# Two-layer graph attention: layer 0's projected units written straight into the score blocks, and one of layer 1's three stack copies made by VectorE

**Trace summary.** How to read it: one execution, slowest core, us unless ns; L and a number is a source line. 1 busy time by engine, 2 the same in 40 slices (tenths; PEclk the granted TensorE clock), 3 DMA queues, 4 the chain that set the end, 5 groups by cost and what they waited for, 6 DMA issues and landing times.

```text
span 4896.1 us, 123624 instructions
## 1 busy us (share of the span) xinstructions
PE 4594.5 (94%) x44044; PEld 3926.1 (80%) x44044; DVE 3034.3 (62%) x5730; ACT 3026.1 (62%) x5863; POOL 1245.9 (25%) x1439
## 2 busy tenths in 40 slices
PE   2999999989999899999999999999999999999998
PEld 2888878878788787887878878788787887878877
DVE  2554866548664585645856468564685646856477
ACT  2653966539675495744957459573595736946378
POOL 1022420234202341034410334103431034301342
PEclk9999999999999999999999999999999999999999
DMA  8222131231402314023140231402414114142131
GB/s 295 59 116 75 55 100 31 115 93 37 108 28 110 97 40 105 23 110 97 41 103 23 110 99 42 106 19 110 105 36 107 63 65 113 33 105 93 40 105 57
DMA packets 138825, 400.02 MB, mean 82 GB/s; under 512 B 27904, under 2 KB 51072, under 8 KB 134656
## 3 DMA queue, kind: packets, MB, share of 16 engines
q1 hardware_dynamic: 116784, 338.70, 22.0%
q0 software_dynamic: 21456, 53.52, 4.7%
HBM read 236.01 MB, written 30.28 MB: 54 GB/s over the span
## 4 chain that ended last, share of the span: by engine, by line
issue 46%; PE 33%; POOL 8%; DMA 6%; SPq 5%; DVE 1%; ACT 1%; POOLq 0%; DVEq 0%; ACTq 0%
PE ps L1083 14%; PE ps L1066 8%; PE ps L1119 8%; SPq L376 4%; DMA arena<-stg 4%; POOL stat L457 2%; POOL O L699 1%; POOL X L695 1%; POOL O L683 1%; POOL stat L455 1%; DMA wv<-split_v 1%; PE ps L980 1%; PE ps L981 1%; PE ps L982 1%; DVE stg L499 1%
## 5 line engine op out<-in xcount | busy, mean ns | idle before, releaser
L931 DVE CUSTOM_DVE_ANT_0 T<-ps,A 128x1024 f32<-128x1024 f32 x1184 | 1446.3, 1223 | 652.1 <-PE ps L1052 482.2
L824 ACT ACTIVATE T<-T,nmax 128x1024 f32<-128x1024 f32 x1264 | 1470.0, 1163 | 23.0 <-DVE nmax L931 23.0
L1083 PE MATMUL ps<-ident,T 128*128 128x128 f32 x10112 | 1313.5, 274 | 2.0
L1083 PEld LDWEIGHTS ps<-ident,T 128*128 128x128 f32 x10112 | 1151.1, 140 | 201.0 <-issue 104.3
L812 ACT COPY PT<-ps 128x512 f32<-128x512 f32 x1280 | 747.7, 584 | 522.4 <-PE ps L1083 521.3
L1119 PE MATMUL ps<-PT,V 128*48 128x128 f32 (+1 forms) x20480 | 913.7, 275 | 5.2
L1119 PEld LDWEIGHTS ps<-PT,V 128*48 128x48 f32 (+1 forms) x20480 | 752.2, 115 | 116.3 <-issue 83.6
L1066 PE MATMUL ps<-arena 96*128 96x512 f32 x1536 | 555.4, 444 | 46.1 <-DVE O L499 23.9
L945 DVE COPY PT<-ps 128x512 f32<-128x512 f32 x768 | 526.7, 686 | 30.2 <-PE ps L1083 30.2
L1052 PE MATMUL ps<-arena 48*128 48x512 f32 x3072 | 427.1, 410 | 29.9 <-DMA arena<-stg 29.8
L528 DVE TENSOR_TENSOR hT<-V,hT 128x512 fp32r<-128x512 f32 x192 | 146.5, 766 | 494.3 <-ACT hT L855 494.3
(11 more groups left out here) (101 smaller groups left out, 6910.5 us busy)
## 6 DMA issues: line engine op xcount, KB each, us to landing
arena<-split_ff SPq DMA_DIRECT2D x96, 768.0 KB, 15.3
A<-in_adj SPq DMA_DIRECT2D x120, 512.0 KB, 3.6
wqk<-split_qk SPq DMA_DIRECT2D x100, 384.0 KB, 5.4
arena<-stg SPq DMA_DIRECT2D x200, 128.0 KB, 5.4
wv<-split_v SPq DMA_DIRECT2D x17, 1152.0 KB, 9.0
arena<-stg SPq DMA_DIRECT2D x304, 64.0 KB, 2.8
arena<-stg POOLq DMA_DIRECT2D x120, 128.0 KB, 5.0
X<-in_x SPq DMA_DIRECT2D x72, 192.0 KB, 4.1
```

Source lines behind the costliest of these rows:

```text
L824: nc.scalar.activation(t_slot(l, s), t_slot(l, s), ACT.Exp, bias=nmax[:, t, h:h + 1], scale=-1.0, accum_out=rsum[:, t, h:h + 1]).then_inc( ...
L931: nc.vector.tensor_tensor_reduce(t_slot(l, s).rearrange("p (a n) -> p a n", a=2), ps[:, 2 * (s % 2):2 * (s % 2) + 2, :], adj_rows(l, t).re ...
L1083: mm = pe.transpose(ps[:, t_bank(i, part), k * P:(k + 1) * P], t_slot(l, i)[:, kk * P:(kk + 1) * P], ident[:])
```

**Timings so far.**

| | before |
|---|---|
| median of 3 runs | 4903.62 us (4896.0 to 4911.52) |
| profiled execution: its own time | 4901.31 us |
| profiled execution: span | 4896.1 us |
| TensorE (PE) busy | 4594.5 us, 94% |
| VectorE (DVE) busy | 3034.3 us, 62% |
| ScalarE (ACT) busy | 3026.1 us, 62% |
| GpSimd (POOL) busy | 1245.9 us, 25% |
| mean granted TensorE clock | 0.987 of full speed |

**Task.**

```python
def layer0(x, adj):                        # 8 heads of 48
    q, k, v = heads(x @ wq + bq), heads(x @ wk + bk), heads(x @ wv + bv)
    a = softmax(q @ k.T * 48 ** -0.5 + adj)
    x = rmsnorm(x + merge(a @ v) @ wo + bo, alpha1, gamma1)
    return rmsnorm(x + silu(x @ w1 + b1) @ w2 + b2, alpha2, gamma2)

def layer1(x, adj):                        # 12 heads of 32
    s = q @ k.T / sqrt(32) + beta * adj    # q, k, v as above
    return merge(softmax(where(adj > 0, s, -9e15)) @ v)

x = layernorm(x + layer0(x, adj))
out = layernorm(x + layer1(x, adj))
```

**Change tried.** In layer 0 the columns of wq and wk are ordered so that a unit of 128 features holds two whole heads (48 rows from row 0 and 48 from row 64) and, in the 16 rows behind each, a third of one of the last two heads. The unit's hi and lo are written where the scores read them; DMA copies put together the last two heads alone. In layer 1 two of the three copies of each head's rows stay with the DMA queues and the third is a VectorE copy of 32 rows, four to a unit, behind the unit's lo part. One v unit moves behind the second set of transposes. The weights of the first two units of the next graph are asked for in the last tile of layer 1's attention, and wv is asked for ahead of the third and fourth unit's weights. Not shown: the biases are loaded in the new order by 12 transfers instead of 6, and layer 0's waits on copies in the attention are gone.

```diff
@@ -45,8 +45,8 @@
 QK = 2 * KT
-UNITS = ([("x", k, 0) for k in range(KT)] + [("qk", u, 0) for u in range(2)] + [("v", t, 0) for t in range(TPC - 1)]
-         + [("x", k, 1) for k in range(KT)] + [("qk", u, 1) for u in range(2)]
+UNITS = ([("x", k, 0) for k in range(KT)] + [("qk", u, 0) for u in range(2)] + [("v", t, 0) for t in range(2)]
+         + [("x", k, 1) for k in range(KT)] + [("v", 2, 0)] + [("qk", u, 1) for u in range(2)]
          + [("qk", 2, 0), ("qk", 2, 1), ("v", TPC - 1, 0)] + [("qk", u, c) for u in range(3, QK) for c in range(NC)]
          + [("v", t, 1) for t in range(TPC, QT)])
 PROJ = len(UNITS)
@@ -86,51 +86,55 @@
     return max((m for m in range(n) if bank_of(l, m) == bank), default=None)
...
-def stack_copies(layer, is_k, h):
-    if layer == 0:
-        half = 64 * (h % 2)
-        return [(0, 2, half), (1, 3, half)] if is_k else [(0, 0, half), (1, 1, half)]
-    return [(0, 1, 0), (0, 1, 32), (1, 1, 64)] if is_k else [(0, 0, 0), (1, 0, 32), (0, 0, 64)]
...
+def head_tile(h):
+    return h // (P // HD[1])
+EXTRA = HEADS[0] - 2
+TAIL = 64 - HD[0]
+def pair_col(is_k, part, pair):
+    return ((2 * is_k + part) * HEADS[0] // 2 + pair) * N
+def stack_col(is_k, h):
+    return (is_k * HEADS[1] + h) * N
+STACK_ROWS = (((0, 0), (1, 32)), ((0, 0), (1, 64)))
+SHIFTED_TO = (64, 32)
...
-COPIES = [(u, c) for c in range(NC) for u in range(2)] + [(u, 0) for u in range(2, QK)]
+COPIES = ([(u, 1) for u in range(QK)],
+          [(u, c) for c in range(NC) for u in range(2)] + [(u, 1) for u in range(2, QK)])
...
+def halved(layer, m):
+    return layer == 1 and m == 0
 def stack_dmas(layer, m, is_k):
-    out = []
-    for c in range(NC if m == 0 else 1):
-        for row, h, off, n in head_pieces(layer, m):
-            for part, blk, at in stack_copies(layer, is_k, h):
-                queue = int((len(out) + 1) * HELPED[0] // HELPED[1] > len(out) * HELPED[0] // HELPED[1])
-                out.append((row, n, part, blk, h, at + off, c, queue))
...
+    moves = []
+    for c in range(NC if halved(layer, m) else 1):
+        if layer == 0:
+            for half in range(2):
+                for part in range(2):
+                    moves.append((64 * half + HD[0], TAIL, part, pair_col(is_k, part, HEADS[0] // 2 - 1),
+                                  64 * half + TAIL * m, c))
+        else:
+            for j in range(P // HD[1]):
+                for part, row in STACK_ROWS[is_k]:
+                    moves.append((j * HD[1], HD[1], part, stack_col(is_k, m * (P // HD[1]) + j), row, c))
+    return [move + (int((i + 1) * HELPED[0] // HELPED[1] > i * HELPED[0] // HELPED[1]),) for i, move in enumerate(moves)]
 def stack_sem(layer, m, is_k):
@@ -318,6 +324,20 @@
                 return v.rearrange("p (k m c) -> p k m c", k=KT, m=KT)
             return v.rearrange("p (k n) -> p k n", k=KT)
+        def split_parts(i, part):
+            dst, src = split_view(i, part), raw_view(i)
+            if PIECES[i][3] != "pairs":
+                return [(dst, src)]
+            heads = raw[i % 3].rearrange("p (k n) -> p k n", k=KT)
+            out_ = []
+            for a in range(2):
+                pair = heads[:, :, 0:EXTRA * HD[0]].rearrange("p k (m a c) -> p a k m c", a=2, c=HD[0])[:, a]
+                tail = heads[:, :, (EXTRA + a) * HD[0]:(EXTRA + a + 1) * HD[0]].rearrange("p k (m c) -> p k m c", c=TAIL)
+                out_.append((dst[:, :, :, 64 * a:64 * a + HD[0]], pair))
+                out_.append((dst[:, :, :, 64 * a + HD[0]:64 * (a + 1)], tail))
+            return out_
         def all_split(q):
             return 16 * sum(piece_outs(j) for j in range(q, NP_, 3))
@@ -350,10 +370,17 @@
             eng.wait_ge(sem_, value)
             eng.sem_inc(waits_passed, 1)
-        def first_weights(sp, l):
-            for u in range(4):
-                sp.dma_start(f32(wqk[:, u, :]), d_qk[l, u // 2, u % 2]).then_inc(wqk_in[u], 16)
+        def unit_weights(sp, l, u):
+            sp.dma_start(f32(wqk[:, u % 4, :]), d_qk[l, u // 2, u % 2]).then_inc(wqk_in[u % 4], 16)
+        def first_weights(sp, l, units):
+            for u in units:
+                if u < 2:
+                    unit_weights(sp, l, u)
             sp.dma_start(f32(wv[:]).rearrange("p h k n -> p (h k n)"), d_v[l]).then_inc(wv_in, 16)
+            for u in units:
+                if u >= 2:
+                    unit_weights(sp, l, u)
         def store_and_next(sp, b, t):
@@ -367,14 +394,23 @@
             m, is_k = u // 2, u % 2
-            cols = slice(chunk * CH, (chunk + 1) * CH) if m == 0 else slice(0, N)
-            wait_alone(eng, proj_done, b * 2 * PROJ + l * PROJ + done("qk", u, chunk if m == 0 else 1))
-            for row, n, part, blk, h, at, c, queue in stack_dmas(l, m, is_k):
-                if queue == mine and (m > 0 or c == chunk):
-                    col = stack_col(l, blk, h)
-                    dst = arena[at:at + n, col + cols.start:col + cols.stop]
-                    eng.dma_start(f32(dst), f32(staging(l, u, part)[row:row + n, cols])
+            cols = slice(chunk * CH, (chunk + 1) * CH) if halved(l, m) else slice(0, N)
+            wait_alone(eng, proj_done, b * 2 * PROJ + l * PROJ + done("qk", u, chunk))
+            for row, n, part, col, at, c, queue in stack_dmas(l, m, is_k):
+                if queue == mine and (c == chunk or not halved(l, m)):
+                    eng.dma_start(f32(arena[at:at + n, col + cols.start:col + cols.stop]),
+                                  f32(staging(l, u, part)[row:row + n, cols])
                                   ).then_inc(stacked[queue][stack_sem(l, m, is_k)], 16)
+        def shift_unit(dve, b, u):
+            is_k, at = u % 2, SHIFTED_TO[u % 2]
+            dve.wait_ge(proj_done, b * 2 * PROJ + PROJ + done("qk", u, 1))
+            for j in range(P // HD[1]):
+                col = stack_col(is_k, u // 2 * (P // HD[1]) + j)
+                mm = dve.tensor_copy(arena[at:at + HD[1], col:col + N], f32(staging(1, u, 0)[j * HD[1]:(j + 1) * HD[1], :]))
+            mm.then_inc(shifted, 1)
         def wait_stacks(eng, b, l, m, is_k):
@@ -389,7 +425,9 @@
         def staging(l, u, part):
-            if (l, u) != (1, QK - 1):
+            if l == 0:
+                return arena[:, pair_col(u % 2, part, u // 2):pair_col(u % 2, part, u // 2) + N]
+            if u != QK - 1:
                 return stg[:, u % 2, part, :]
             return o_space(2 * part).bitcast(F32R)
@@ -601,15 +639,15 @@
                     if l == 1:
                         sp.wait_ge(ao_ready, b * QT + QT)
-                        first_weights(sp, l)
+                        first_weights(sp, l, range(4))
                         sp.wait_ge(x_ready, b * QT + QT)
                         sp.dma_start(adj_rows(l, 0), adj[b, 0:P, :]).then_inc(adj_in[0], 16)
-                    for u, c in COPIES:
+                    for u, c in COPIES[l]:
                         copy_stacks(sp, b, l, u, c, 0)
                         if u + 4 < QK and c == 1:
                             sp.wait_ge(proj_ready, b * 2 * PROJ + l * PROJ + done("qk", u, 1))
-                            sp.dma_start(f32(wqk[:, u, :]), d_qk[l, (u + 4) // 2, u % 2]).then_inc(wqk_in[u], 16)
+                            unit_weights(sp, l, u + 4)
                         if u == 3:
                             sp.dma_start(adj_rows(l, l), adj[b, l * P:(l + 1) * P, :]).then_inc(adj_in[l], 16)
@@ -632,9 +670,14 @@
                     else:
                         store_and_next(sp, b, QT - 3)
+                        wait_alone(sp, mask_ready, b * QT + QT)
+                        wait_alone(sp, sum_ready, b * NSTEP + NSTEP - HEADS[1])
+                        for u in range(2):
+                            unit_weights(sp, 0, u)
                         sp.wait_ge(sum_ready, b * NSTEP + NSTEP)
                         wait_alone(sp, pt_ready, b * 2 * NSTEP + 2 * NSTEP)
-                        first_weights(sp, 0)
+                        first_weights(sp, 0, range(2, 4))
                         for t in range(QT - 2, QT):
                             store_and_next(sp, b, t)
                         for t in range(QT):
@@ -765,12 +818,15 @@
                     nc.scalar.copy(xT[:, 0, i, sl], src).then_inc(proj_hi, 1)
                 else:
                     m, is_k = i // 2, i % 2
-                    if c == 0 and m > 0 and (l, i) != (1, QK - 1):
+                    if l == 1 and c == 0 and 0 < i // 2 and i != QK - 1:
                         wait_stacks(act, b, l, m - 1, is_k)
+                        act.wait_ge(shifted, b * QK + i - 1)
                     nc.scalar.activation(staging(l, i, 0)[:, sl], src, ACT.Identity,
                                          bias=bqk[:, l, is_k, m:m + 1]).then_inc(proj_hi, 1)
+            for q in range(3):
+                act.wait_ge(split_out[q], all_split(q))
             for n in range(KT):
                 hi_unit(0, 0, n)
@@ -869,9 +925,11 @@
             for i in range(NP_):
```

(92 more changed lines are left out.)

**Estimate beforehand.** TensorE sets the pace, so only its idle time, mostly where a layer's units are projected, can be won. 25 + 24 + 10 - 8 - 5 = 46 us of 4903.62 gives about 4857 us, range 4812 to 4898.

**Outcome.** The kernel now needs 1.7% less time.

| | before | after |
|---|---|---|
| median, timed side by side (4 runs each) | 4907.49 us (4896.0 to 4911.52) | 4821.86 us (4819.01 to 4824.44) |
| span of the profiled execution | 4896.1 us | 4818.2 us |
| PE busy / idle in the span | 4594.5 / 301.6 us | 4580.3 / 237.9 us |
| DVE busy | 3034.3 us | 3172.5 us |

The ratio is 0.9829, 95% interval 0.981 to 0.9848: 85.6 us faster at the medians, against 46 us forecast. The time lies inside the stated range, and almost twice the forecast gain came.

A forecast was written before the change was run, and what follows sets the result against it.

The forecast's parts named there:

- Layer 0's copies: Layer 0's scores wait 29.8 us for stack copies; only the last head pair still needs them: 25 us won.
- a longer prologue: Prologue's longer wait for all weight stores, together with the finer splits: 5 us lost.
- The v unit behind the second transposes: The moved v unit, 1.59 us, fills 16 waits for xT after the second transposes, 1.9 us each: 24 us won.
- Layer 1's copies: Layer 1's scores wait for copies and the last unit's lo part; a third fewer transfers may give 10 us.
- The charge of 1 us per graph: 24 added VectorE copies per batch mostly fit its idle time but precede the first score reductions: 8 us lost in all.
- The weights, left out of the sum: First weights asked for earlier may add a few us more, not counted in the forecast.
- The slower rival: VectorE copies take 1.2 us each, exceeding its idle time; each batch 10 us later: 4930 us; slower given 0.09.

The follow-up runs named there:

- the first two pairs: Moved v unit against its old place: with landing alone, 4836.78 against 4865.24 us; in the changed kernel with the weights' order put back, 4826.62 against 4847.49 us.

**Why the forecast had the direction and half of the gain.**

**Main cause.** The change took 63.7 us of TensorE's idle time away (301.6 us before, 237.9 us after in the profiled executions). Layer 0's projected units landing in the score blocks without copies is the largest part: with that alone the kernel took 4865.24 us, 44 us less than before, of the 86 us that the whole change won, and 33.9 us of the idle time were gone. The other three parts were each put back alone and beside others, in three pairs of kernels: the moved v unit was worth 28, 21 and 0 us, one of layer 1's copies on VectorE 12, 10 and 18 us, the earlier weights 5, 26 and 3 us. They do not add up; one reason is that the time of the same matmuls changed from kernel to kernel too.

**Layer 0's copies: forecast 25 us, less 5 us for a longer prologue; measured 44 us in all.** The mechanism was right and the size was off. The forecast took one wait, that of the scores for copies (29.8 us), and kept a rest of it. All of it went, and with it 4.2 us that were not counted because they do not name the copies: v units among the first scores waited for the staging's lo part. Layer 0's attention became 188.43 - 183.96 = 4.5 us shorter per graph; in the second graph TensorE's idle time in it fell from 3.34 to 0.37 us. The last head pair, which is still copied, never shows a wait. The prologue lost 7.4 us against 5 forecast, since the first xT is now written only when all split weights are stored: ScalarE waits 7.49 us for those stores. The other 10 us of the 44 are not idle time. Beside this kernel the one before ran at mean clocks with a median of 0.984, this one at 0.985 to 0.987 (median 0.9865); 0.0025 x 4870 us is about 12 us, an estimate.

**The v unit behind the second transposes: forecast 24 us, measured 28, 21 and 0 us.** The wait for xT outside the prologue fell from 31.0 to 10.2 us, and by 20 to 22 us in each pair. About 3 us of that came back as a wait of the transposes for x, and TensorE's idle time fell by 13.8, 17.1 and 17.6 us: the mechanism was right, the term somewhat too large. The times differ more, because the busy time of the same matmuls moved as well: with the moved unit it was 12.1 and 4.9 us less in the first two pairs, and 21.2 us more in the third, at a mean clock of 0.988 instead of 0.992. So neither the 28 nor the 0 us is the worth of the filled wait.

**Layer 1's copies: forecast 10 us won and 8 us charged; measured 10 to 18 us.** The price of one VectorE copy was right: four took 2.78 us, 0.70 us each, against 0.68 us forecast. The step that failed is the sum behind it. The forecast took the wait of layer 1's scores to be one for copies (22.2 us) and one for the last unit's lo part (23.9 us), and looked for the gain there. That wait did not shrink (46.1 us before, 45.9 us after), and all but 4 to 5 us of it is one for the lo part: in every graph, before and after, the first score starts 0.4 to 0.5 us behind the last unit's lo part. The gain is in the length of the stretch ahead of it: with the VectorE copies layer 1's projections are 1.8 to 2.7 us shorter per graph (43.41 against 41.15 us in one pair), and TensorE's waits there for the fifth and sixth unit's weights (8.6 us before) and for the staging's lo part (7.9 us before) are gone in all four kernels that have these copies. A third fewer transfers let the last staging slot be written 5.1 us earlier in the second graph, and the VectorE copies that stand before the last unit give 2.9 us of that back. The charge of 1 us per graph was too small and the gain of about 1.3 us far too small.

Two prices of these copies were on no list: the program ends about 5 us later behind its last matmul with the VectorE copies than without them, and without the earlier weights the wait for wv grows (2.5 to 6.1 us and 3.1 to 12.5 us). TensorE's whole idle time fell by 10.7 and 0.8 us in two pairs and rose by 2.5 us in the third; the same matmuls took 5.2, 11.1 and 18.3 us less, and with it the kernels came out 12, 10 and 18 us faster.

**The weights, left out of the sum.** The waits for wqk and wv (8.6 and 6.5 us) are gone. Asking earlier took 15.2, 14.7 and 5.3 us of idle time away in three pairs and was worth 5, 26 and 3 us; in the second of these, with the v unit in its old place, the busy time fell by 18.8 us as well. The wait for wqk went for another reason: the weights of the fifth and sixth unit stand in the sync queue behind the copies, of which there are now fewer.

**What no term held: the clock.** TensorE's busy time fell by 14.2 us for the same matmuls. In 14 runs of the kernel before the mean granted clock was 0.980 to 0.988, with a median of 0.9835, and in 4 runs of the changed one 0.988 to 0.989. (0.988 - 0.9835) x 4860 us is about 22 us, which is roughly the difference between the 86 us timed and the 63.7 us of idle time. The direction of the forecast is owed to its mechanisms; the clock's share of the gain has no term in it, and for the forecast that share is luck.

**The slower rival** needed VectorE copies of 1.2 us. They took 0.70 us; VectorE's busy time in layer 1's projections rose from 21.20 to 35.09 us, in a stretch of 40.89 us.

**Open.** Why the placement of one v unit changes how often the clock falls is not shown. In both kernels TensorE idled 1.36 us ahead of the second graph's projections; in one the clock fell behind it (mean 0.91 over 20 us), in the other it stayed at 1.00. Nor is it shown why the end of the program is longer with the VectorE copies. The earlier weights were not run with neither the v unit nor the copies beside them.

**What to carry to other kernels.**

A wait list names what landed last, not all that a buffer holds up: when copies from a staging slot go, look also for the waits of whoever writes the slot next, and for the loads that stand behind those copies in the same queue. Price an added pass by where it stands in the chain that frees the next slot, not by whether it fits into the engine's idle time. Whatever one edit seems to be worth, much or nothing, split it into TensorE's idle time and the busy time of the same matmuls before judging its mechanism, and undo it a second time beside another edit.

**What the runs showed of the hardware.**

- A VectorE copy between SBUF tiles of 32x1024 float32, written as float32r to other partitions, took 0.70 us (2.78 us for four), as long as the copy of half as many columns, 128x512, out of PSUM (0.686 us). The Trainium skill ("VectorE: DVE Perf Modes", "The perf-mode tier table" and its part "Why PSUM operands drop a tier") lists float32 copies at twice the rate when both sides are in SBUF, and at the single rate with an operand in PSUM; the trace agrees.
- Issuing a copy on the sync queue took a median of 0.59 us, in the kernel before and in the changed one with layer 1's three DMA copies, and in the latter 21 of them held up the load behind them to 14.25 us after the first (1043.71 to 1057.96). The Trainium skill ("DMA: Bandwidth & Descriptors", "Issuing engines are not separate DMA queues") calls the sequencer's time to start a transfer usually small beside the transfer; here copies of 128 KB landed in a median of 4.8 us and of 64 KB in 2.7 us, several side by side, and the issue time was what delayed the weights.
- Two kernels that differ in the place of one unit, with 17.6 us more idle time in one (255.5 against 237.9 us), took the same time, at mean clocks of 0.992 and 0.988. Over the eight kernels the same 44044 matmuls took 4559.1 us (at 0.992) to 4596.2 us (at 0.985).
